# Expert masks on 64 rows, gate on both row halves, tokens turned once, and the last chunk's norm moved into the recurrent steps

## What was changed

It touches six places. (1) The two mask matmuls of a pair read 64 rows of `pick` and `expert_mask` and not 16 (the further rows hold zeros), and the mask is evacuated on all 128 rows. (2) The four gate matmuls of a chunk alternate between the row halves of the tokens' columns and write to two banks, which VectorE adds the bias to in two instructions. (3) The normed tokens are turned once, by four transposes, and VectorE copies the result to both row halves in two instructions; before, TensorE wrote both halves by eight matmuls. (4) At the end of attention the turn and mix of the last image stand ahead of, and behind, the turning of the recurrence's weights, which moves one step later, and chunk 0's columns and choice come ahead of a guess on VectorE; chunk 1's turn comes after the first up matmuls. (5) The first projection stands ahead of the last chunk's fourth turn and last down matmuls. (6) The last chunk's norm is cut in three parts, done by VectorE in the second, third and fourth recurrent steps; its turn stands at the end of the fifth step and its evacuation at the start of the sixth.

```diff
--- before.py
+++ after.py
@@ -51,6 +51,7 @@
         xn = sb("xn", [P, TILES, 2, D])
         xn_flat = xn[:, :, :, :].rearrange("p t c d -> p (t c d)")
         x1_tok = xn_flat[:, 0:TILES * D].rearrange("p (t d) -> p t d", d=D)
+        o_last = x1_tok[:, 0:4, :]
         xn_tok = xn_flat[:, TILES * D:].rearrange("p (t d) -> p t d", d=D)
         ident = sb("ident", [P, P])
         stat = sb("stat", [P, 2, TILES])
@@ -265,7 +266,9 @@
         UP_BANKS = (0, 1, 6, 7)
         TURN_BANK, MASK_BANK, Y_BANK, ROWS_BANK = 2, 3, 4, 5
         MASK_ROWS = 2 * EXPERTS
+        GATE_BANKS = (MASK_BANK, TURN_BANK)
         O_BANKS = (2, 3, 2, 3, 6, 7)
+        LATE_TURN = 4
         SCALE = float(D // HEADS) ** -0.5
 
 
@@ -684,7 +687,7 @@
                     act.wait_ge(fold_set, 1)
                     act.activation(pick[:, :, :], fold[:, 0:EXPERTS].unsqueeze(2).to_broadcast([P, EXPERTS, P]), ACT.Copy, scale=BARRED)\
                        .then_inc(pick_set, 1)
-                if isinstance(s, int) and s == IMAGES:
+                if isinstance(s, int) and s == IMAGES + 1:
                     recurrent_weights()
 
             def recurrent_weights():
@@ -949,6 +952,8 @@
                     queries(s + 1, 0)
                 if older:
                     turn(s - 2)
+                if s == IMAGES + 1:
+                    recurrent_weights()
                 if now:
                     scores(s, e, 1)
                 if after:
@@ -968,26 +973,25 @@
                     weigh(s - 1, 1 - e, 2)
                 if s == IMAGES:
                     gate_scores(0)
-                    recurrent_weights()
 
             def norm_turn(c):
 
                 pe.wait_ge(norm1_ready, pairs_of(c))
-                wait(pe, cols_taken, c)
+                wait(pe, cols_taken, 2 * c)
                 for i in range(4):
-                    for half in range(2):
-                        last = mm(ps[D * half:D * half + D, TURN_BANK, P * i:P * i + P], xn_tok[:, 4 * c + i, :], ident[:, :])
+                    last = tr(ps[0:D, TURN_BANK, P * i:P * i + P], xn_tok[:, 4 * c + i, :])
                 last.then_inc(x1_turned, 1)
 
             def gate_scores(c):
 
                 if c == 0:
                     pe.wait_ge(ld_moe, 9 * 16)
-                pe.wait_ge(cols_taken, c + 1)
+                pe.wait_ge(cols_taken, 2 * c + 2)
                 wait(pe, emask_taken, c)
                 for i in range(4):
                     t0 = P * (4 * c + i)
-                    last = mm(ps[:, MASK_BANK, EXPERTS * i:EXPERTS * i + EXPERTS], x_cols[0:D, t0:t0 + P], fraw[0:D, FWG:FWG + EXPERTS])
+                    rows_, c0 = slice(D * (i % 2), D * (i % 2) + D), EXPERTS * (i // 2)
+                    last = mm(ps[:, GATE_BANKS[i % 2], c0:c0 + EXPERTS], x_cols[rows_, t0:t0 + P], fraw[rows_, FWG:FWG + EXPERTS])
                 last.then_inc(gate_ready, 1)
 
             def turn_mask(c):
@@ -1041,7 +1045,7 @@
 
                 pe.wait_ge(emask_taken, ch + 1)
                 for e in (2 * pair, 2 * pair + 1):
-                    rows_ = slice(D * (e % 2), D * (e % 2) + MASK_ROWS)
+                    rows_ = slice(D * (e % 2), D * (e % 2) + D)
                     mm(ps[:, UP_BANKS[e % 4], :], pick[rows_, e, :], expert_mask[rows_, 512 * ch:512 * ch + 512], start=False)\
                         .then_inc(up_ready, 1)
 
@@ -1069,10 +1073,12 @@
                 pe.wait_ge(o_ready, c + 1)
                 if c in (2, 3):
                     pe.wait_ge(xT_taken, c - 1)
-                if c >= 4:
+                if c == 4:
                     pe.wait_ge(gelu_done, 8 * CHUNKS)
+                if c == 5:
+                    pe.wait_ge(mixo_used, 2 * LATE_TURN)
                 for i in range(4):
-                    last = tr(ps[0:D, O_BANKS[c], P * i:P * i + P], xn_tok[:, 4 * c + i, :])
+                    last = tr(ps[0:D, O_BANKS[c], P * i:P * i + P], o_last[:, i, :] if c == CHUNKS - 1 else xn_tok[:, 4 * c + i, :])
                 last.then_inc(o_turned, 1)
 
             def project(t):
@@ -1171,12 +1177,12 @@
                 last.then_inc(mixo_ready, 1)
 
             turn_mask(0)
-            norm_turn(1)
             pe.wait_ge(wt2_evac, 6)
             pe.wait_ge(pick_set, 1)
             pe.wait_ge(fold_set, 1)
             pe.wait_ge(b2_low, 1)
             up(0, 0)
+            norm_turn(1)
             bar(0, 0)
             for ch in range(CHUNKS):
                 for pair in range(4):
@@ -1191,10 +1197,10 @@
                         gate_scores(ch + 1)
                     if ch == CHUNKS - 1:
                         turn_o(pair)
-                    if (ch, pair) == (CHUNKS - 1, 3):
+                    down(ch, pair)
+                    if (ch, pair) == (CHUNKS - 1, 2):
                         pe.wait_ge(xT_taken, 1)
                         project(0)
-                    down(ch, pair)
                     if pair == 1 and ch:
                         rows(ch - 1)
                     if pair == 2 and ch + 1 < CHUNKS:
@@ -1203,11 +1209,9 @@
             rows(CHUNKS - 1)
             turn_o(4)
             project(1)
-            turn_o(5)
             project_rest(1)
-            pe.wait_ge(xT_taken, 6)
+            pe.wait_ge(xT_taken, 5)
             pe.wait_ge(x1_added, CHUNKS - 1)
-            pe.wait_ge(last_added, 1)
             for t in range(IMAGES):
                 ahead = t + 2 < IMAGES
                 for c in range(3):
@@ -1226,6 +1230,10 @@
                 if t:
                     sum_end(t)
                 sum_reading(t)
+                if t == LATE_TURN:
+                    turn_o(CHUNKS - 1)
+                    pe.wait_ge(xT_taken, CHUNKS)
+                    pe.wait_ge(last_added, 1)
             turn_state(IMAGES - 1)
             output_rows(IMAGES - 1)
 
@@ -1433,13 +1441,17 @@
             def take_cols(c):
 
                 dve.wait_ge(x1_turned, c + 1)
-                dve.tensor_copy(x_cols[:, 512 * c:512 * c + 512], ps[:, TURN_BANK, :]).then_inc(cols_taken, 1)
+                for half in range(2):
+                    dve.tensor_copy(x_cols[D * half:D * half + D, 512 * c:512 * c + 512], ps[0:D, TURN_BANK, :]).then_inc(cols_taken, 1)
 
             def choose(c):
 
                 dve.wait_ge(gate_ready, c + 1)
-                st.then(dve.tensor_tensor(gate[:, :, :], ps[:, MASK_BANK, 0:4 * EXPERTS].rearrange("p (t e) -> p t e", e=EXPERTS),
-                                          bg_sb[:, :].unsqueeze(1).to_broadcast([P, 4, EXPERTS]), ALU.add))
+                for half in range(2):
+                    st.count(dve.tensor_tensor(gate[:, half:4:2, :],
+                                               ps[:, GATE_BANKS[half], 0:2 * EXPERTS].rearrange("p (t e) -> p t e", e=EXPERTS),
+                                               bg_sb[:, :].unsqueeze(1).to_broadcast([P, 2, EXPERTS]), ALU.add))
+                dve.wait_ge(vec, st.n)
                 for a in range(EXPERTS):
                     if a:
                         st.count(dve.tensor_tensor(beats[:, :, a, 0:a], gate[:, :, 0:a],
@@ -1457,8 +1469,7 @@
             def take_mask(c):
 
                 dve.wait_ge(emask_ready, c + 1)
-                rows_ = slice(0, D + MASK_ROWS)
-                dve.tensor_copy(expert_mask[rows_, 512 * c:512 * c + 512], ps[rows_, MASK_BANK, :]).then_inc(emask_taken, 1)
+                dve.tensor_copy(expert_mask[:, 512 * c:512 * c + 512], ps[:, MASK_BANK, :]).then_inc(emask_taken, 1)
 
             def attention_step(s, e, q):
                 for r in range(ROUNDS):
@@ -1474,13 +1485,13 @@
                     evacuate_v(s - 1, 1 - e)
                 if e == 1 and in_range(s - 2):
                     sum_pair(q - 1)
+                if isinstance(s, int) and s == IMAGES:
+                    take_cols(0)
+                    choose(0)
                 if e == 0 and in_range(s - 4):
                     guess_pair(q - 2)
                 if isinstance(s, int):
                     split_weights(s)
-                    if s == IMAGES:
-                        take_cols(0)
-                        choose(0)
 
             for pp in range(2):
                 take_queries(0, 0, pp)
@@ -1514,25 +1525,34 @@
                 dve.tensor_scalar(xT[:, 512 * c:512 * c + 512], ps[0:D, O_BANKS[c], :], lnT[:, 0:1], lnT[:, 1:2], ALU.mult, ALU.add)\
                    .then_inc(xT_taken, 1)
 
-            def norm_last(c):
-
-                t = tiles4(c)
-                st.then(sum_chunk(c))
-                st.then(dve.tensor_scalar(sum2[:, t], sum2[:, t], -1.0 / D, None, ALU.mult))
-                st.then(dve.tensor_tensor(x1_tok[:, t, :], h[:, t, :], across(sum2[:, t], 4), ALU.add))
-                dve.wait_ge(guess2_ready, c)
-                st.then(dve.tensor_tensor(sq1[:, :, :], x1_tok[:, t, :], x1_tok[:, t, :], ALU.mult))
-                st.then(guess_chunk(c))
-                y, a = rstd2[:, :, t], half2[:, :, t]
+            LAST = CHUNKS - 1
+            last_t = tiles4(LAST)
+
```

(38 more changed lines are left out.)

## The computation

```python
# experts, on the layer-normed tokens x (1536 tokens, 64 features)
gate_scores = x @ Wg + bg
_, idx = top_k(gate_scores, 2)
mask = one_hot(idx, 8).sum(axis=-2)
h = gelu(einsum('td,edh->teh', x, W1) + b1, approximate=False)
y = einsum('teh,ehd->ted', h, W2) + b2
tokens = tokens + einsum('ted,te->td', y, mask)
# recurrence, on layer_norm(tokens): step t takes image t
qkv = einsum('sbd,ed->sbe', layer_norm(tokens), slow_W)
# split into q, k, v, rk, rv, beta, rbeta for 8 heads; then per step
v_old = W @ k; W = W + (beta * (v - v_old)) outer k; z = W @ q
# and the same once more with state R, query softmax(h_previous); output rows = tokens + h @ out_W
```

## Where the time went without the edit

| | |
|---|---|
| time, median of 3 runs | 985.25 us (984.68 to 986.38) |
| the profiled execution's own time | 981.58 us |
| its span, first to last instruction | 979.8 us |
| granted TensorE clock, mean | 0.895 |
| TensorE busy | 815.4 us (83%) |
| VectorE busy | 756.7 us (77%) |
| GpSimd busy | 567.5 us (58%) |
| ScalarE busy | 275.9 us (28%) |

### Its profile

The page is one execution under the profiler, slowest core; times in us unless marked ns, Lnnn a source line. Parts: engine busy times, 40 slices in busy tenths (PEclk is TensorE's granted clock), DMA queues, the critical chain, the costliest instruction groups (busy, mean ns, idle before and its releaser), DMA issues.

```text
span 979.8 us, 11175 instructions
## 1 busy us (share of the span) xinstructions
PE 815.4 (83%) x3804; PEld 497.5 (51%) x3804; DVE 756.7 (77%) x1145; ACT 275.9 (28%) x874; POOL 567.5 (58%) x419
## 2 busy tenths in 40 slices
PE   5989999889998588899889889789789697778373
PEld 5977777764443144454445445445445353445362
DVE  2456787743343668789999899999999999893887
ACT  0136767643434344232123022020202000000240
POOL 2000232131434559999988999989898897631101
PEclk9989999978998578899988989898989898999675
DMA  9400000000000000000000000000000000000001
GB/s 158 75 1 1 2 1 1 1 1 1 1 1 1 0 1 0 1 0 1 0 1 0 1 0 1 1 0 1 0 1 0 0 1 0 1 0 1 0 1 32
DMA packets 17655, 7.08 MB, mean 7 GB/s; under 512 B 10076, under 2 KB 17446, under 8 KB 17606
## 3 DMA queue, kind: packets, MB, share of 16 engines
q1 hardware_dynamic: 10950, 3.95, 2.4%
q10 hardware_dynamic: 6400, 2.41, 1.6%
q0 software_dynamic: 256, 0.08, 0.2%
HBM read 5.64 MB, written 0.79 MB: 7 GB/s over the span
## 4 chain that ended last, share of the span: by engine, by line
DVE 30%; PE 10%; POOL 9%; issue 9%; ACT 2%; DVEq 1%; ACTq 0%; POOLq 0%
PE ps L810 9%; POOL prod L518 6%; DVE prod L1630 5%; DVE ps L1633 5%; DVE ps L1636 5%; DVE prod L1620 4%; POOL xn L545 3%; DVE ps L1599 2%; DVE over L1732 1%; DVE tie L1726 1%; DVE ksum L1589 1%; DVE QE L1643 1%; PE ps L814 1%; DVE top L1642 1%; ACT hs L766 1%
## 5 line engine op out<-in xcount | busy, mean ns | idle before, releaser
L810 PE MATMUL ps<-prod,ident 128*128 128x384 f32 x752 | 283.8, 531 | 72.5 <-DVE prod L1620 72.4
L810 PEld LDWEIGHTS ps<-prod,ident 128*128 128x128 f32 x752 | 150.9, 207 | 203.0 <-issue 75.5
L518 POOL TENSOR_TENSOR prod<-keys 128x2304 f32<-128x2304 f32 (+2 forms) x45 | 203.3, 4531 | 1.2
L1620 DVE TENSOR_TENSOR prod<-values,ps 128x1536 f32<-128x1536 f32 (+1 forms) x102 | 164.1, 1620 | 14.2 <-ACT values L784 6.8
L526 POOL TENSOR_TENSOR prod<-keys,QE 128x1536 f32<-128x1536 f32 (+3 forms) x40 | 117.8, 2957 | 9.8 <-DVE ps L1633 9.7
L1599 DVE TENSOR_REDUCE ps<-prod 128x72 f32<-128x2304 f32 (+2 forms) x45 | 102.9, 2290 | 8.9 <-POOL prod L518 8.8
L810 PE MATMUL ps<-xn,ident 128*128 128x384 f32 x272 | 99.1, 515 | 0.7 <-POOL xn L545 0.7
L810 PE MATMUL ps<-slowT,xT 64*128 64x486 f32 (+3 forms) x224 | 77.1, 594 | 17.3 <-ACT beta L737 17.3
L652 ACT ACTIVATE probs<-ps,negmax 128x192 f32<-128x192 f32 x192 | 78.1, 420 | 47.1 <-DVE negmax L1383 46.8
L545 POOL TENSOR_TENSOR xn<-values,coef_old 128x3072 f32<-128x3072 f32 (+1 forms) x13 | 56.8, 4370 | 39.1 <-DVE coef_old L1687 22.6
L774 ACT ACTIVATE ps<-QE 128x384 f32<-128x384 f32 x15 | 7.4, 494 | 250.8 <-DVE QE L1643 250.8
(11 more groups left out here) (227 smaller groups left out, 1317.0 us busy)
## 6 DMA issues: line engine op xcount, KB each, us to landing
pixels<-in_x_dram ACTq DMA_DIRECT2D x24, 64.0 KB, 8.2
pixels<-in_x_dram SPq DMA_DIRECT2D x24, 64.0 KB, 7.8
out_dram<-h SPq DMA_DIRECT2D x3, 256.0 KB, 2.6
W_raw<-in_L_ffn_W_dram SPq DMA_DIRECT2D x2, 256.0 KB, 9.0
h<-in_txt_dram ACTq DMA_DIRECT2D x2, 128.0 KB, 7.9
h<-in_txt_dram ACTq DMA_DIRECT2D x1, 256.0 KB, 12.5
W_sb<-in_L_ffn_W_dram SPq DMA_DIRECT2D x1, 256.0 KB, 11.0
tokW_raw<-in_L_tok_W_dram SPq DMA_DIRECT2D x1, 192.0 KB, 3.4
```

The costliest lines, as they stand in the source:

```text
L518: pool.tensor_tensor(GRAM_ROWS[m % 2][:, 0:n, :], KK[:, 3 * c:3 * c + n, :], by_unit(KK[:, t, :], n), ALU.mult).then_inc(gram_prod, 1)
L810: return pe.matmul(o, lhsT, rhs, start=start, stop=stop)
L1620: dve.tensor_tensor(by_width(SUM_ROWS[m % 3][:, 0:n, :]), by_width(UU[:, first:first + n, :]), over_width(weights[:, first:first + n, :]), ...
```

## A guess before measuring

The matrix engine was taken to set the time in the experts. From 985.25 us, 12.6 us up to the experts' end, 2.5 us at the seam and 0.4 us for the first projection gave 969.75, said as 969.8 us; range 963.5 to 976.5.

## On the chip

New time over old: 0.9862, so faster.

| | before | after |
|---|---|---|
| median | 984.96 us (4 runs) | 970.5 us (4 runs, 966.61 to 974.73) |
| ratio | | 0.9862, 95% interval 0.9832 to 0.9892 |
| the profiled execution's own time | 981.58 us | 974.73 us |
| its span | 979.8 us | 972.7 us |

The account below looks back on a forecast made before the run.

Parts of the forecast that it names:

- TensorE sets the time of the experts: In the experts: the matrix engine runs without a gap, so every shortened instruction counts in full; 12.6 us up to their end.
- VectorE's room: Copy of the tokens, now two instructions: the vector engine was said to have room for it in every chunk.
- Each of 24 mask pairs: Experts: on 64 rows the two mask matmuls run side by side without change of array shape; 0.28 us each, 6.7 us.
- The gate saves: Gate's eight records, spread over both row halves: 0.6 us expected for 1.05 us, 2.2 us less over five later chunks.
- The turns save: Chunks 2 to 5: four plain transposes take 0.63 us where turning a chunk twice takes 1.09 us; 1.9 us less.
- The entry: Entry of the experts: half clock, shorter turn and gate, and weights filling the wait ahead of the last mix; about 1.8 us.
- The seam: Experts to recurrence: without the last norm the second projection starts about 5 us earlier; 2.5 us less after charges.
- 1.3 us charged for the norm's pieces in the steps: Steps 2 to 4: about 7 us of vector work returns, mostly hidden by waits; 1.3 us charged.
- 1.2 us for the late turn: The late turn and its evacuation stand in the chain and cost 1.2 us.
- The first projection ahead of the last turn: At the seam: issuing the first projection before the last turn adds a gain of 0.4 us.

## Looking back

### Why the prediction came out near, and which step of it failed

The main cause is the shorter matmul work in the experts. With masks on 64 rows, the gate on both row halves and single turns, and nothing else of the change, the kernel took 972.93 us against 983.42 us before, and the whole change took 972.79 us beside it. In the traces the last down matmuls of the experts start 13.7 us earlier, counted from a fixed point ahead of the experts, the turn of the last image but one in attention (103.04 us before, 89.34 us after); 12.9 us of that come with the three parts alone. From the first down matmuls to the last (the chunks) the gain is 9.65 us: 4.41 us from the masks (measured by putting them back alone), 1.81 us from four gates (measured the same way), 1.9 us from four turns (0.47 us each between starts; not put back alone, but the rest of the sum leaves room for 1.8 us), and about 1.6 us because the first chunk's down and next up matmuls ran at half clock before (1.91 and 1.80 us) where at full clock they take 1.01 and 1.06 us. That last part has one trace of the kernel before behind it, so it may belong to the execution.

*TensorE sets the time of the experts, so every shorter instruction counts in full.* Right within the chunks: the savings per instruction add up to the stage's length, and no wait for another engine appeared. At the entry one did. The copy of the tokens' columns, now two instructions, takes VectorE 1.39 us for 0.68 us, and with the three parts alone TensorE waits 2.40 us for it ahead of the first gate, where it waited 1.70 us before; the forecast had called VectorE's room enough. In the whole change, which also puts this copy ahead of the guess, the wait is 1.42 us.

*Each of 24 mask pairs (the two mask matmuls of a pair of experts) saves 0.28 us, 6.7 us in all, since they keep the row split of the up matmuls and run side by side.* The direction was right, the term was too large (about 4.4 to 4.8 us), and one of its two reasons fell. The two mask matmuls ran side by side before the change as well: on 16 rows a pair took 0.50 us, the single bias matmul of the same 512 columns 0.45 us. From its start to the next instruction the pair even takes longer now, 0.63 us for 0.43 us. What was won is the place of its start: 0.57 us behind the start of the up pair and not 1.06 us, so that it runs beside the second half of the up matmuls, which shortens up and mask together by 0.20 us. Where a turn stands between the up and the mask pair, once in each of the chunks two to five, mask and following down stand 0.43 us apart as before, and nothing is won. Ahead of the gate it is 0.29 us, and the stretch from gate to bias matmul also loses 0.11 us. No row of the trace had shown the 0.28 us. The Trainium skill, TensorEngine Tiling (Array Packing), section Key Properties, says that a change of tiling mode drains the engine while tiles of one mode run independently; the trace agrees in the starts, 0.57 us against 1.06 us behind the up pair.

*The gate saves 0.45 us each, 2.2 us.* Right: 0.45 us each, measured by putting it back. *The turns save 1.9 us.* Right by the traces.

*The entry (from that fixed point to the first down matmuls) gives 1.8 us.* Too small: 4.05 us in the traces, 23.52 us before and 19.47 us after, and 19.33 and 19.34 us in two more traces of kernels with the same entry. The three parts alone brought 3.3 us of it, the new order 0.8 to 0.9 us more. Part of what is missing can be the clock. Windows of the entry and the first chunk (the granted clock is the number before the last two), before:

```profile
212.00:220.00 8.00, 7.08 (x47) 6.37 (x48) 2.95 (x21) 3.46 (x9) 2.74 (x12) 0.62 0.00 0
220.00:228.00 8.00, 8.00 (x41) 4.16 (x42) 3.25 (x13) 2.53 (x4) 4.06 (x16) 0.71 0.00 0
```

After:

```profile
212.00:220.00 8.00, 7.34 (x50) 5.78 (x52) 5.13 (x28) 3.46 (x9) 2.36 (x13) 0.68 0.01 2
220.00:228.00 8.00, 8.00 (x41) 3.06 (x39) 4.39 (x25) 3.62 (x6) 4.26 (x17) 0.89 0.00 0
```

And the run that differs from after only much later, in the sixth recurrent step:

```profile
212.00:220.00 8.00, 6.19 (x56) 4.52 (x56) 5.58 (x29) 3.83 (x10) 1.97 (x10) 1.00 0.01 2
220.00:228.00 8.00, 8.00 (x42) 2.91 (x41) 4.39 (x25) 4.48 (x8) 5.16 (x19) 1.00 0.00 0
```

That last run had the same instructions in the entry as the changed kernel and took 17.20 us for it, not 19.47 us, at a mean granted clock of 0.90 over the entry and not 0.74. So 2 us of the entry can come and go with the clock alone, and part of the 4.05 us may belong to the execution, not to the change. How much, one trace of the kernel before does not settle.

*The seam (from the last down matmuls to the first maximum over the state on VectorE, in the second recurrent step) is worth 2.5 us: 5 us won, 1.3 us charged for the norm's pieces in the steps, 1.2 us for the late turn.* This step failed, in the two charges. The win was there: at like clocks the seam became 6.3 us shorter (38.02 and 31.74 us, clock 0.58 and 0.59) or 5.2 us (38.82 and 33.60 us, clock 0.54 and 0.55), since the keys no longer wait for the norm. But the steps gave back 9.5 us between the traces of before and after: 0.3, 1.3 and 2.3 us in the three windows with a piece of the norm, 4.2 us in the one with the late turn, and 1.4 us in the next, which two other executions of kernels with the norm moved do not show. So waits on VectorE next to a piece of the norm did not hide it as charged: the three windows together took 60.0 us before, 59.6 us with the three parts alone, and 63.9 to 64.6 us in four traces with the norm moved, 3.9 to 5.0 us more where 1.3 us had been charged. Two traces with windows at a lower clock stand outside this: 66.2 us with the norm moved, and 63.0 us with it put back alone.

The late turn cost 4.2 to 4.5 us and not 1.2 us: the charge left out its place. On TensorE it stands behind readings that wait for GpSimd, and in-order VectorE stood idle for 4.64 us ahead of the evacuation, with products ready behind it. With two of those products moved ahead of the evacuation, that window became 2.6 to 2.9 us shorter, and seam and steps (on to the maximum of the seventh step) took 147.6 us in that one trace.

As the change has it, seam and steps took 151.7, 153.0, 153.1 and 155.8 us in four traces, and 148.0, 148.4 and 152.8 us in the three with norm and turn at the seam: only one of the pairs that one can form shows a gain, of 1 us, the others losses of up to 8 us. No gain of 2.5 us is there, and the times, 972.79 us against 972.93 us for all these parts, do not show one either.

*The first projection ahead of the last turn: 0.4 us.* The second half of that projection starts 2.99 us behind the start of the last down matmuls, and 3.56 us before, so it was 0.6 us there. These 0.6 us lie within the seam, and the seam's length does not show them: with the norm put back alone it took 38.82 us with this projection moved, and 38.01 us with the three parts alone, where it is not.

So the nearness is in part luck. An entry and clock gain that was too small in the forecast stood against a mask term too large by about 2 us. The seam, forecast at 2.5 us of gain, gave nothing or less, and in the traces experts, seam and steps together became 10.5 us shorter (251.46 us before, 240.99 us after), not the 15.5 us of the forecast. The medians of four executions each, 984.96 and 970.5 us, lie 14.5 us apart, but the later pair, with more executions on one chip, 983.42 and 972.79 us, only 10.6 us. The mechanism that carries the gain, shorter matmul work in stages that TensorE fills, was forecast and shown; that the total came within 0.7 us rests on misses of both signs and on the spread of four executions.

### What to carry to other kernels

In this kernel matmuls on few rows that stand among matmuls on 64-row halves were cheaper on 64 rows padded with zeros (0.20 us a pair), but only where the neighbour ahead had the same split; look at the start times of the pair, as busy time hides the overlap. When work is moved off a seam into waits of later steps, charge it by the chain, not by the idle sum: piece by piece, and with what an in-order engine stands behind. A late hand-over (a turn on one engine, its evacuation on another) goes behind the work that the second engine has ready; here that won back 2.6 to 2.9 of 4.2 us and more.

### What the runs showed of the hardware

Where TensorE had no wait and the full clock, a stage repeated to 0.01 us (69.86 to 69.87 us in five traces). Elsewhere the same code differs: up to the turn of the last image but one in attention it took between 201.42 and 206.02 us. The granted clock as the profile gives it does not always tell why. These eight matmuls are the same ones of two executions, that of the kernel with the gate on one row half and that with the three parts alone; the first reached that turn at 201.42 us, the second at 205.40 us:

```profile
69.67 0.92 PE L813 MATMUL ps<-x_both,Qs 64*128 64x192 f32 x8 [1.72 <-ACT x_both L620]
69.99 1.65 PE L813 MATMUL ps<-x_both,Qs 64*128 64x192 f32 x8 [1.73 <-ACT x_both L620]
```

From 70 to 78 us the profile gives a granted clock of 1.00 for both, and 0.50 for a third execution in which the same eight took 1.65 us. So a slow stretch is better read from the time of a known instruction than from this number alone.

The last piece of the norm became slower by its place. At the seam its first two operations take 0.42 and 0.43 us (VectorE, three parts alone):

```profile
309.14 0.42 DVE L1547 TENSOR_TENSOR xn<-xn,rstd 128x256 f32<-128x256 f32 x1
309.60 0.43 DVE L1549 TENSOR_TENSOR xn<-xn,rstd 128x256 f32<-128x256 f32 x1
```

In the fourth step of the changed kernel:

```profile
366.06 0.66 DVE L1552 TENSOR_TENSOR xn<-xn,rstd 128x256 f32<-128x256 f32 x1
366.75 1.59 DVE L1554 TENSOR_TENSOR xn<-xn,rstd 128x256 f32<-128x256 f32 x1
```

GpSimd at that time:

```profile
363.65 2.78 POOL L538 TENSOR_TENSOR xn<-values,gram_old 128x1536 f32<-128x1536 f32 x1
366.39 1.67 POOL L501 TENSOR_TENSOR values<-values,beta 128x768 f32<-128x768 f32 x1
```

The first operation ended 0.29 us behind GpSimd's first (363.65 + 2.78 = 366.43 us). The second took 1.59 us and ended 0.28 us behind GpSimd's multiplication (366.39 + 1.67 = 368.06 us); it was 1.58 to 1.59 us in all five traces of kernels with the norm moved, and in all five both operations ended 0.27 to 0.29 us behind GpSimd's, though the first took anything from 0.47 to 0.86 us. The Trainium skill, SBUF — State Buffer, section Who interferes with whom, describes a port pair that VectorE and GpSimd share and lock against each other; the end times agree with it, but no run took GpSimd's operation away with the piece left in its place, so the cause is not shown. The second operation alone became 1.2 us longer; how much of that the step's length carries is not shown either.
